# Reordering ScalarE and VectorE inside an expert block of a mixture-of-experts stage

**Profiler page.** The page is one execution under the profiler, slowest core; times in us unless marked ns, Lnnn a source line. Parts: engine busy times, 40 slices in busy tenths (PEclk is TensorE's granted clock), DMA queues, the critical chain, the costliest instruction groups (busy, mean ns, idle before and its releaser), DMA issues. The chain is left out here.

```text
span 1024.8 us, 18540 instructions
## 1 busy us (share of the span) xinstructions
PE 814.2 (79%) x6353; PEld 508.4 (50%) x6353; DVE 641.1 (63%) x1238; ACT 488.8 (48%) x950; POOL 281.7 (27%) x261
## 2 busy tenths in 40 slices
PE   0682676778858898887877988999899998999893
PEld 0342232333424343422322354778787887878782
DVE  4546566876687779677788328455555555555552
ACT  1210301455424654366577521466666666666662
POOL 5004003010211000000000002265556555655543
PEclk9895777679868999898696997899999999999997
DMA  7421461016111531034434113133333333333332
GB/s 270 123 60 64 132 167 43 32 54 159 66 50 47 159 75 48 23 106 159 139 125 155 33 41 104 34 55 58 59 64 59 56 57 64 61 56 60 59 43 31
DMA packets 72072, 83.22 MB, mean 81 GB/s; under 512 B 10288, under 2 KB 65200, under 8 KB 71856
## 3 DMA queue, kind: packets, MB, share of 16 engines
q1 hardware_dynamic: 57008, 61.25, 19.5%
q0 software_dynamic: 14976, 20.78, 12.7%
HBM read 52.71 MB, written 29.29 MB: 80 GB/s over the span
## 5 line engine op out<-in xcount | busy, mean ns | idle before, releaser
L1600 PE MATMUL gu_ps<-xt,w 128*128 128x256 f16 x1872 | 215.8, 276 | 29.1 <-ACT xt L1321 29.1
L1600 PEld LDWEIGHTS gu_ps<-xt,w 128*128 (+1 forms) x1872 | 181.7, 99 | 62.9 <-issue 39.5
L672 ACT ACTIVATE p<-st 128x512 f32<-128x512 f32 x256 | 138.7, 595 | 125.2 <-PE st L1156 124.8
L883 DVE TENSOR_REDUCE neg_max<-sc 128x2 f32<-128x1024 f32 x128 | 156.3, 1221 | 59.7 <-PE sc L1132 58.9
L1391 POOL DMA_INDIRECT out<-y,block_rows x78 | 125.1, 1604 | 139.7 <-ACT y L1351 118.6
L1614 PE MATMUL dn_ps<-w,h 128*128 (+1 forms) x936 | 108.6, 273 | 1.4 <-DVE h L1518 1.4
L1509 DVE TENSOR_SCALAR up<-up 128x512 f32<-128x512 f32 x78 | 42.6, 546 | 96.8 <-ACT up L1337 96.8
L1383 POOL DMA_INDIRECT gx<-xr_d,block_rows x78 | 86.0, 1102 | 53.1 <-DVE block_rows L1491 30.1
L1132 PE MATMUL sc<-kz,sq 48*128 48x512 f16 x256 | 63.2, 462 | 42.4 <-DVE neg_max L883 38.7
L1614 PEld LDWEIGHTS dn_ps<-w,h 128*128 128x128 f16 x936 | 89.9, 98 | 11.4 <-issue 1.6
L580 POOL COPY rden_rows<-rden 128x512 f32<-128x512 f32 x16 | 10.8, 677 | 266.8 <-DVE rden L904 266.8
(11 more groups left out here) (200 smaller groups left out, 1114.4 us busy)
## 6 DMA issues: line engine op xcount, KB each, us to landing
stack_d<-t SPq DMA_DIRECT2D x16, 256.0 KB, 2.6
raw<-in_gate_up_t SPq DMA_DIRECT2D x4, 1024.0 KB, 5.0
raw_next<-in_gate_up_t SPq DMA_DIRECT2D x4, 1024.0 KB, 5.6
sq<-stack_d SPq DMA_DIRECT2D x16, 192.0 KB, 3.6
kz<-stack_d SPq DMA_DIRECT2D x16, 192.0 KB, 4.6
sq<-stack_d SPq DMA_DIRECT2D x32, 96.0 KB, 3.2
kz<-stack_d SPq DMA_DIRECT2D x32, 96.0 KB, 3.2
ctx_pad<-in_ctx SPq DMA_DIRECT2D x4, 512.0 KB, 4.0
```

The lines of the kernel that those rows point to most:

```text
L672: act.activation(p32[:, n // 2 % RING, 2 * (n % 2) + i, :], st[:, i, :], ACT.Exp, scale=QSCALE).then_inc(s_exp, 1)
L883: dve.tensor_reduce(neg_max[:, qt, :, pair], sc[:], AX.X, ALU.max, negate=True).then_inc(m_max, 1)
L1600: ins = pe.matmul(gu_ps[:, 2 * half + g, q * ROWS:(q + 1) * ROWS], weights(i, wi, slice(col, col + P)), xt[:, i % 2, kd, xi, :], start=(j ...
```

**Old kernel.**

- time, median of 3 runs (lowest to highest): 1029.71 us (1019.78 to 1035.69)
- time of the profiled execution; its span: 1026.56 us; 1024.8 us
- busy share of the span: TensorE, VectorE, ScalarE, GpSimd: 79%, 63%, 48%, 27%
- gate activation (L1331), 128x256, one: 459 ns, x156
- first and last start of the block's scaling (L1351): 665.5 and 1009.7 us
- busy in 800 to 850 us: TensorE, VectorE, ScalarE, GpSimd: 45.10, 28.21, 32.70, 29.57 us
- granted TensorE clock, 700 to 1000 us: 1.00

**Task.**

```python
logits = x @ router_weight.T + router_bias
topk_logits, topk_idx = jax.lax.top_k(logits, TOP_K)            # TOP_K = 4
topk_w = jax.nn.softmax(topk_logits.astype(jnp.float32), axis=-1)
combine = combine.at[jnp.arange(N)[:, None], topk_idx].set(topk_w)
gate_up = jnp.einsum('nd,ejd->nej', x, gate_up_proj) + gate_up_proj_bias   # D = 256, 2 * I = 1024
gate, up = jnp.split(gate_up, 2, axis=-1)
gate = jnp.minimum(gate, SWIGLU_LIMIT)
up = jnp.clip(up, -SWIGLU_LIMIT, SWIGLU_LIMIT)
act = (up + 1.0) * gate * jax.nn.sigmoid(SWIGLU_ALPHA * gate)
out = jnp.einsum('nei,edi->ned', act, down_proj) + down_proj_bias
y = jnp.einsum('ned,ne->nd', out, combine)
return x + y
```

**Patch.** In the loop over blocks, ScalarE does gate and up of both halves, then the copy of the turned rows, then both high halves; before, the first high half stood between the two halves' gate and up. VectorE does its two multiplications, the first low half, then the bias addition of block i, then the second low half; before, each low half followed its own multiplication, and the bias addition came last. The arithmetic is the same.

```diff
@@ ScalarE
             for i in range(NB):
                 if i + 1 < NB:
                     unit(2 * i + 2)
-                    high_half(2 * i + 2)
                     unit(2 * i + 3)
                     if i + 2 < NB:
                         take_x(i + 2)
+                    high_half(2 * i + 2)
                     high_half(2 * i + 3)
                 scale_y(i)
@@ VectorE
                     unit(2 * i + 2)
                     if i + GX + 1 < NB:
                         list_rows(i + GX + 1)
-                    low_half(2 * i + 2)
                     take_share(i + 1)
                     unit(2 * i + 3)
+                    low_half(2 * i + 2)
+                collect(i)
+                if i + 1 < NB:
                     low_half(2 * i + 3)
-                collect(i)
```

**Effect.** Faster: a run takes 3.2% less time than it did.

The changed kernel took 993.97 us, the median of 4 runs (990.09 to 996.01), against 1029.24 us before (1019.78 to 1035.69). The ratio is 0.9683, 95% interval 0.9607 to 0.9758: faster by 3.2%; the medians are 35 us apart. The profiled execution took 990.09 us, its span is 988.2 us, 36.6 us less than the span before.

What follows compares the result with a forecast made beforehand. The prediction took TensorE as the bound, held up only by waiting for the copy: 29.1 us of waits less some 4 us for look-ups gave about 25 us, from 1029.7 to 1004 us, 8 times in 10 between 996 and 1014.

Steps and rivals of the forecast that it cites:

- Faster, because TensorE waits for the copy of the turned rows and then no longer does: Expert blocks: TensorE's only hole, 0.65 us a block and 29.1 us in all, was the wait for ScalarE's copy; most returns.
- The copy was late because the first high half and its wait for the product stood ahead of it: ScalarE before the copy: the first high half waits for VectorE's product, about 1.7 us a block, 68.2 us in all.
- the half of it that the prediction relied on: ScalarE's list: taking the first high half's wait from ahead of the copy was to return most of 29.1 us.
- the other half it took for harmless: VectorE's list: the low halves that move behind the copy are wanted only by the next turn's down matmuls.
- ScalarE's own work, 7.0 us a block, is below TensorE's 8.5, so TensorE sets the pace: Each expert block: ScalarE's summed work of about 7.0 us fits below TensorE's 8.5 us, so TensorE should set the pace.
- ScalarE's new order is harmless: ScalarE's list: the two high halves moved behind the copy are wanted only by the next turn's down matmuls.
- The copy ahead of both high halves: ScalarE after the last up activation: the 1.04 us copy ends near 809.8, a microsecond before the down matmuls do.
- The way to end slower, down waiting for the low half in every block: Down matmuls: late halved values grow TensorE's hole by 0.6 us a turn, 23 us over 38 turns, about 1052 us; chance of slower 0.05.
- 25 us: Whole kernel: the expected gain, 29.1 us of TensorE waits less some 4 us, or 2.4%.
- the hole of 0.65 us: TensorE between the down matmuls' end at 810.76 and the next gate and up: 0.65 us idle, waiting for the copy.
- 4 us were held back for register look-ups: Blocks that a register look-up delays: some 4 us of the 29.1 us wait were expected to remain.

**Why the prediction was right on the direction and wrong on the cause.**

The main cause: before, ScalarE and VectorE formed a ring of 9.13 us a block, and TensorE, which needs 8.32 us, waited for it. VectorE added the down bias of a finished block only behind the last low half, and that behind the last high half; ScalarE could scale the block, and start the gate of the next one, only behind that addition. With the bias addition moved ahead of the last low half, and nothing else touched, the kernel took 991.55 us against 1025.78 before it (ratio 0.9666, 0.9627 to 0.9705), as much as the whole change gave (0.9683, 0.9607 to 0.9758).

- **Faster, because TensorE waits for the copy of the turned rows and then no longer does: right.** That wait fell from 29.1 to 1.2 us, and TensorE became nearly the whole of the chain that ended last (34% of the span, where it had 2%; ScalarE 0%, where it had 15%).
- **The copy was late because the first high half and its wait for the product stood ahead of it: wrong.** This is the step that failed. With ScalarE's list changed alone, which takes exactly that away, the kernel took 1036.4 us, slower than before by 0.85% (0.52 to 1.19%): VectorE's old list then held the second product behind a low half that now waited for a high half behind the copy. With VectorE's list changed alone ScalarE still idled 1.24 us before the first high half, and the kernel took 990.65 us. With the bias addition moved and nothing else, 60.2 of the 68.2 us of idle time ahead of the high halves stayed, and the gain came all the same: that wait was large, and it was not the cause. The copy was late because the ring made ScalarE's whole list late: before, the copy began 2.26 us after the down matmuls did (807.98 and 810.24), and with only the bias addition moved 1.16 us after them (802.62 and 803.78), with the high half still ahead of it. The prediction did not speak of the bias addition, whose move alone gives the whole gain. That the change came out faster was in so far luck: the half of it that the prediction relied on makes the kernel slower by itself, and the other half it took for harmless.
- **ScalarE's own work, 7.0 us a block, is below TensorE's 8.5, so TensorE sets the pace: the conclusion came out, the argument did not carry it.** ScalarE had the same work before, and the period was 9.12 us. What counts here is the length of the ring that goes through both engines, and it was never added up.
- **ScalarE's new order is harmless: right only beside VectorE's.** With the whole change but the bias addition left behind both low halves, the kernel took 991.58 us: ScalarE's new list with the first low half behind the second product is a second way to a ring short enough. There ScalarE's list does the work: with the first low half moved alone, and ScalarE's old list, the ratio was 1.0016 (0.9976 to 1.0056). Either way suffices; the two gains do not add, since TensorE's own 8.32 us is the floor under both.
- **The copy ahead of both high halves: this detail matters.** With the copy behind them the kernel took 1023.59 us, and gate and up waited for it 0.71 us in the turns shown, 27.4 us in all.
- **The way to end slower, down waiting for the low half in every block: it did not come.** That wait was 0.3 us in all, against 1.4 before.
- **25 us: too small.** By medians it was 35.3 us, and 993.97 us is below the forecast range, which began at 996. Two terms were mis-sized. First, the hole of 0.65 us was taken for the whole loss of a turn, but the period fell by 0.80 us (9.12 to 8.32). From the start of the down matmuls to the next start of gate and up took 3.43 us before (807.98 to 811.41) and 2.62 after (809.81 to 812.43), 0.81 us less. The row shows only 0.65 of that as idle, because its idle time begins at the end of the last matmul: 48 matmuls take 5.40 us and one has 273 ns, so they follow each other every (5.40 - 0.273) / 47 = 0.109 us, and in an unbroken stream the next would have started 0.16 us before that end. So a shown hole of 0.65 is 0.81 us of lost time, and over 38 turns this adds 6 us. It also makes the 8.5 us that the prediction gave TensorE 8.32. Second, 4 us were held back for register look-ups, in which VectorE loads from a table which rows and which expert's bias the next blocks take. Before, a look-up held VectorE up by 0.72 us inside the ring, and TensorE's wait in that turn was 1.69 us; after, TensorE waits for the copy only once, 1.2 us in the loop's first turn, since the ring has room for the look-ups. The Trainium skill, "TensorE: Matmul & The Clock Gate", section "Single matmul latency", gives (398 + N) / 2.4 ns for one bf16 matmul of N columns at the high clock, 272.5 ns for 256 columns, and the section "Back-to-back issue gap" 262 cycles between two as the isolated gap, 109 ns. The spacing in the trace agrees, with 109 ns, and the granted clock was 1.00 in this stretch, the 2.4 GHz level; the 273 ns agree too, but the profile models where a matmul ends, so they are no measurement.

The sum as measured: 27.9 us of waits for the copy (29.1 - 1.2), 38 x 0.16 = 6.2 us of stream restarts, 1.1 us less wait for the last low half at the end (1.4 to 0.3 us): 35.2 of the 36.6 us between the two spans. The first two make 34.1 us; from the first to the last gate-and-up matmul it took 362.9 us before (638.5 to 1001.4) and 328.7 after (638.4 to 967.1), 34.2 less. The other 1.4 us were not traced.

**What to carry to other kernels.**

When the busiest engine waits a little in every turn, follow the chain of waits round one whole turn and add up the ring; a busy sum of one engine, or a large idle time in a list of groups, did not show it here. In that ring look for work that stands ahead of a hand-over without being needed for it: here a subtraction that only the next turn's matmuls read stood ahead of the addition that released the other engine, and moving it one place was worth 3.3%. A hole in this stream of matmuls cost more than the idle time shown, 0.81 us for 0.65; the distance between starts, before and after, gives the loss.

**What the hardware showed that was not expected.**

The clip of up (VectorE, one 128x512 float32 operation) mostly ran in two lengths. Before, the first half's took 0.68 us and the second half's 0.43, mean 546 ns; after, both took 0.43, mean 429 ns. In the timelines looked at, it took 0.68 us when it began 0.65 us after a row addition had begun on GpSimd (806.18 and 806.83 before), and 0.43 us when it began 0.9 us or more after (806.84 and 807.82 after). With the whole change but the bias addition put back behind both low halves, a clip that began 1.28 us after a row addition (803.07 and 804.35) took 0.53 us, so that distance alone does not fix the length. There the clip took 572 ns on the average and the kernel 991.58 us all the same, so this did not bear on the result there. No run isolates its cause.
